# A mixture-of-experts block on eight cores: the chain between attention and experts reordered, and expert weights loaded in halves

### What is the reference?

```python
# x (4, 512, 128), 16 heads of 8, 8 experts of inner size 512, 128 slots per expert
mod = (silu(c) @ wmod).reshape(4, 6, 1, -1)          # sa, ca, ga, sb, cb, gb; |ga|, |gb| at least 0.25
h = layernorm(x) * (1 + ca) + sa
q, k, v = heads(h @ Wq.T), heads(h @ Wk.T), heads(h @ Wv.T)
q, k = rope(q), rope(k)
probs = softmax(causal(q @ k.T * SCALE))
x = x + ga * (merge(probs @ v) @ Wo.T)
h = layernorm(x) * (1 + cb) + sb
affinity = softmax(h @ gate_w.T, axis=-1).transpose(0, 2, 1)   # (b, expert, token)
gating, idx = top_k(affinity, 128)                   # each expert picks its 128 tokens
x_in = h[bidx, idx]
y = (silu(x_in @ w_gate[e].T) * (x_in @ w_up[e].T)) @ w_down[e].T
out = zeros.at[bidx, idx].add(gating * y)
return x + gb * out
```

### Which lines change?

Five things are changed.

- `weigh` goes through the key tiles in the outer loop and waits for the mask only before the diagonal tile; before that it waits for the exponentials.
- Dummy matmuls of 256 columns stand at seven places of the tail (5, 2, 2, 2, 3, 2 and 5 of them), each with a place in the rotation of banks.
- Expert 0's ranks are begun early: the affinities of the first three token tiles are spread, compared and counted before the last tile's logits are taken. Once the last tile's affinity is there, its tile is spread, four comparisons of 128 columns are made, and one column of counts is formed. The five dummies of 512 columns now stand between the spreading and that count.
- One-hot matrices are announced tile by tile, and `gather` waits tile by tile. `turn_halves` and its copy on ScalarE come after the first gather.
- Each expert's weights come as two DMAs of half the columns: the first once unit e is masked, the second once `place_maxima(e + 2)` has read its bank.

```diff
@@ -52,8 +52,11 @@
 
 
 FINISH_AFTER = {1: [("gates", 0)], 3: [("shift", 0)], 4: [("heads", 0)], 5: [("normed", 0)], 6: [("project", 0)],
-                8: [("centred", 0), ("heads", 1)], 9: [("route", 0), ("normed", 1)], 10: [("project", 1)]}
-TAIL = [("heads", 2), ("centred", 1), ("normed", 2), ("route", 1), ("project", 2), ("centred", 2), ("route", 2)]
+                8: [("centred", 0), ("heads", 1)], 9: [("route", 0), ("normed", 1)], 10: [("project", 1), ("warm", 0)]}
+TAIL = [("warm", 1), ("heads", 2), ("centred", 1), ("warm", 2), ("normed", 2), ("route", 1), ("warm", 3), ("project", 2),
+        ("warm", 4), ("spread", 0), ("centred", 2), ("warm", 5), ("route", 2), ("count", 0), ("warm", 6)]
+
+DUMMIES = (5, 2, 2, 2, 3, 2, 5)
 
 ROTATING = 8
 WARM_UP = (0, 0, 5)
@@ -200,6 +203,8 @@
         aff_rows = sb("aff_rows", [E * PARTS, S], BF16)
         beats = sb("beats", [128, 2, T, S], BF16)
         beaten = sb("beaten", [128, E, T])
+        beaten_early = sb("beaten_early", [128, T])
+        fixed_early = sb("fixed_early", [128, T])
         fixed = sb("fixed", [128, E, T])
         rank = sb("rank", [128, E, T])
 
@@ -244,6 +249,7 @@
             "apart", "own_steps", "parts_turned", "aff_rows_ready", "y_steps"))
         aff_spread, beats_ready, counted, rank_steps, onehot_ready = (sem(n) for n in (
             "aff_spread", "beats_ready", "counted", "rank_steps", "onehot_ready"))
+        beats_early, blank_count = sem("beats_early"), sem("blank_count")
         gathered, onehot_turned, gating_summed, gating_ready, x_exp_ready, onehot_t_ready = (sem(n) for n in (
             "gathered", "onehot_turned", "gating_summed", "gating_ready", "x_exp_ready", "onehot_t_ready"))
         gate_full, up_full, silu_done, inner_done = (sem(n) for n in (
@@ -293,7 +299,9 @@
             sp.dma_start(wmod_sb[:, 2 * D:], wmod[:, 2 * D:]).then_inc(in_mod_late, 16)
             for e in range(E):
                 sp.wait_ge(masked, e + 1)
-                sp.dma_start(weights[:, e, :], expert_w[e]).then_inc(in_expert[e], 16)
+                sp.dma_start(weights[:, e, 0:EXPERT_WIDTH // 2], expert_w[e][:, 0:EXPERT_WIDTH // 2]).then_inc(in_expert[e], 16)
+                when_read(sp, "turn", e + 2)
+                sp.dma_start(weights[:, e, EXPERT_WIDTH // 2:], expert_w[e][:, EXPERT_WIDTH // 2:]).then_inc(in_expert[e], 16)
             sp.wait_ge(result_ready, 1)
             sp.dma_start(out.rearrange("n d s -> (n d) s"), result[:, :]).then_inc(out_stored, 16)
             sp.wait_ge(out_stored, 16)
@@ -556,8 +564,6 @@
                 when_read(act, "project", g)
             act.copy(x2_own[:, :, :].rearrange("p c (n d) -> p c n d", n=2),
                      x2[:, :, 0:HALF].rearrange("p (n c) d -> p c n d", n=2)).then_inc(own_ready, 1)
-            act.wait_ge(halves_turned, 1)
-            act.copy(x2_halves[:, :], bank[:, 4, 0:S // 2]).then_inc(halves_ready, 1)
             def take_gathered(e):
                 act.wait_ge(gathered, e + 1)
                 if e >= 2:
@@ -572,6 +578,8 @@
                 act.copy(turned_to, bank[:, 6, 0:S // 2].bitcast(BF16)).then_inc(onehot_t_ready, 1)
 
             take_gathered(0)
+            act.wait_ge(halves_turned, 1)
+            act.copy(x2_halves[:, :], bank[:, 4, 0:S // 2]).then_inc(halves_ready, 1)
             act.wait_ge(parts_turned, 1)
             act.copy(aff_rows[:, :], bank[0:E * PARTS, 7, 0:S // 2].bitcast(BF16)).then_inc(aff_rows_ready, 1)
             for e in range(E):
@@ -700,10 +708,13 @@
                 pairs = UNITS[WEIGHED[w][0]][1][0] // 2
                 for u in units:
                     t, sets = UNITS[u]
-                    pe.wait_ge(masked, u + 1)
-                    for n, j in enumerate(sets):
-                        column = (j // 2 - pairs) * 128
-                        for kt in range(t + 1):
+                    for i in range(RT):
+                        when_read(pe, "exp", u, i)
+                    for kt in range(t + 1):
+                        if kt == t:
+                            pe.wait_ge(masked, u + 1)
+                        for n, j in enumerate(sets):
+                            column = (j // 2 - pairs) * 128
                             for i in range(RT):
                                 at = n * 128 * (t + 1) + kt * 128
                                 last = pe.matmul(bank[rows(i), k, column:column + 128],
@@ -759,7 +770,40 @@
                     for n, t in enumerate(tiles_in(g)):
                         last = pe.matmul(bank[:, k, n * E:(n + 1) * E], x2_turned[:, t, :], gate_scaled[:, :],
                                          start=True, stop=True)
-                last.then_inc(full[k], 1)
+                elif name == "warm":
+
+                    for n in range(DUMMIES[g]):
+                        last = pe.matmul(bank[:, k, 0:256], ident_b[:, :], ident_b[:, :].unsqueeze(1).to_broadcast([128, 2, 128]),
+                                         start=True, stop=True)
+                        if n == 0:
+                            last.then_inc(free[k], 1)
+                elif name == "spread":
+
+                    pe.wait_ge(aff_ready, 2)
+                    for t in range(T - 1):
+                        last = pe.transpose(tiles_of(k)[:, t, :], affinity[:, t, 0:1].to_broadcast([128, 128]), ident[:, :])
+                elif name == "count":
+
+                    pe.wait_ge(consts, 4)
+                    pe.wait_ge(beats_early, 1)
+                    for j in range(T - 1):
+                        count_tile(bank[:, k, j:j + 1], 0, j)
+                if name != "count":
+                    last.then_inc(full[k], 1)
+
+            def count_tile(out_column, e, j):
+
+                for i in range(j + 1):
+                    last = pe.matmul(out_column, beats[:, e % 2, i, (j - i) * 128:(j - i + 1) * 128], ones_b[:, :],
+                                     start=(i == 0), stop=(i == j))
+                return last
+
+            def finish_first_ranks():
+
+                pe.wait_ge(aff_ready, 3)
+                pe.wait_ge(beats_early, 1)
+                pe.transpose(tiles_of(bank_of("spread", 0))[:, T - 1, :], affinity[:, T - 1, 0:1].to_broadcast([128, 128]),
+                             ident[:, :]).then_inc(aff_spread, 1)
 
             pe.wait_ge(in_bits, 16)
             pe.wait_ge(k_sets, 1)
@@ -822,23 +866,20 @@
             def count(e):
 
                 pe.wait_ge(beats_ready, e + 1)
-                if e:
-                    pe.wait_ge(rank_steps, 2 * e)
+                if e >= 2:
+                    pe.wait_ge(rank_steps, 2 * e - 1)
                 for j in range(T):
-                    for i in range(j + 1):
-                        last = pe.matmul(bank[:, 1, j:j + 1],
-                                         beats[:, e % 2, i, (j - i) * 128:(j - i + 1) * 128], ones_b[:, :],
-                                         start=(i == 0), stop=(i == j))
+                    last = count_tile(bank[:, 1, j:j + 1], e, j)
                 last.then_inc(counted, 1)
 
             def gather(e):
 
-                pe.wait_ge(onehot_ready, e + 1)
                 if e == 0:
                     pe.wait_ge(xpart3, 3)
                 if e:
                     pe.wait_ge(x_exp_ready, e)
                 for t in range(T):
+                    pe.wait_ge(onehot_ready, T * e + t + 1)
                     for n in range(PARTS):
                         last = pe.matmul(bank[:, 2, 0:SLOTS], xn_parts[:, t, n, :],
                                          onehot[:, e % 2, t, :], start=(t == 0 and n == 0),
@@ -862,7 +903,7 @@
                 last.then_inc(gating_summed, 1)
 
             def gate(e):
-                pe.wait_ge(in_expert[e], 16)
+                pe.wait_ge(in_expert[e], 32)
                 pe.wait_ge(x_exp_ready, e + 1)
                 if e:
                     pe.wait_ge(silu_done, e)
@@ -915,15 +956,19 @@
                                          start=(e == 0 and n == 0), stop=(e == E - 1))
                 last.then_inc(scattered, 1)
 
+            finish_first_ranks()
+            warm_up(WARM_UP[2], bank_of("warm", 6))
+            pe.wait_ge(beats_ready, 1)
+            count_tile(bank[:, bank_of("count", 0), T - 1:T], 0, T - 1).then_inc(full[bank_of("count", 0)], 1)
+            last_ranks = (bank_of("spread", 0), bank_of("count", 0))
             for k in range(ROTATING):
+                if k not in last_ranks:
+                    pe.wait_ge(free[k], TOTAL[k])
+            spread_affinity(1)
+            for k in last_ranks:
                 pe.wait_ge(free[k], TOTAL[k])
-            pe.wait_ge(aff_ready, 3)
-            spread_affinity(0)
+            gather(0)
             turn_halves()
-            warm_up(WARM_UP[2], 3)
-            count(0)
-            spread_affinity(1)
-            gather(0)
             for e in range(E):
                 gate(e)
                 if e + 1 < E:
@@ -944,6 +989,7 @@
         def _(dve):
 
```

(50 more changed lines are left out.)

### What does the profiler show before the change?

One profiled execution on the slowest core, in us unless ns is written; L12 is line 12 of the kernel. 1 busy time (PEld: TensorE's weight loads), 2 busy tenths in 40 slices (PEclk: granted clock), 3 DMA queues, 4 the chain that ended last, 5 costly groups with the idle time before them and its releaser, 6 DMA issues.

```text
span 123.6 us, 4386 instructions; the slowest of 8 cores (122.3 to 123.6 us)
## 1 busy us (share of the span) xinstructions
PE 103.4 (84%) x1795; PEld 84.6 (68%) x1795; DVE 77.8 (63%) x265; ACT 54.0 (44%) x124; POOL 33.6 (27%) x86
## 2 busy tenths in 40 slices
PE   0389988899999789979993643899999999999971
PEld 0368768778877377766882432558988998999960
DVE  5837496749675385984615152557878879879331
ACT  4534587162755525617468224506324334333410
POOL 6320660321472202041242416400033033033210
PEclk9999999999999999999999655559999999999999
DMA  3880000165227881525000000000000000000001
GB/s 98 213 234 7 0 5 0 21 204 144 73 43 220 260 277 61 149 78 211 5 0 0 0 5 0 0 0 0 5 3 5 0 0 5 0 0 5 0 3 42
DMA packets 2611, 7.35 MB, mean 59 GB/s; under 512 B 416, under 2 KB 928, under 8 KB 2592
## 3 DMA queue, kind: packets, MB, share of 16 engines
q1 hardware_dynamic: 2448, 7.07, 19.2%
q10 hardware_dynamic: 144, 0.01, 0.1%
HBM read 6.95 MB, written 0.13 MB: 57 GB/s over the span
## 4 chain that ended last, share of the span: by engine, by line
PE 70%; DVE 15%; issue 6%; ACT 5%; POOL 1%; DVEq 0%; POOLq 0%; ACTq 0%
PE bank L653 9%; PE bank L634 8%; PE bank L709 7%; PE bank L883 6%; PE bank L871 6%; DVE maxima L1025 6%; PE bank L623 4%; PE bank L843 4%; PE bank L688 3%; PE bank L638 3%; PE bank L913 3%; PE bank L897 3%; PE bank L593 2%; ACT probs L483 2%; PE bank L829 2%
## 5 line engine op out<-in xcount | busy, mean ns | idle before, releaser
L1025 DVE TENSOR_REDUCE maxima<-bank 128x1 f32<-128x384 f32 (+3 forms) x44 | 26.0, 636 | 14.3 <-PE bank L638 14.3
L483 ACT ACTIVATE probs<-bank 128x512 f32<-128x512 f32 (+1 forms) x44 | 21.1, 563 | 15.4 <-PE bank L653 15.4
L348 POOL TENSOR_SCALAR_AFFINE_SELECT probs<-probs 128x512 f32<-128x512 f32 x16 | 9.9, 635 | 37.8 <-ACT probs L483 37.8
L653 PE MATMUL bank<-q_sets,k_kinds 32*128 32x128 f32 x320 | 15.4, 288 | 2.1 <-DVE q_sets L1034 1.1
L1139 DVE SCALAR_TENSOR_TENSOR beats<-bank,affinity,later 128x512 bf16<-128x512 f32 (+3 forms) x32 | 15.7, 546 | 1.4 <-PE bank L804 1.4
L653 PEld LDWEIGHTS bank<-q_sets,k_kinds 32*128 32x128 f32 x320 | 12.7, 185 | 4.5 <-DVE q_sets L1034 2.1
L634 PE MATMUL bank<-k_kinds,q_sets 32*128 32x256 f32 (+3 forms) x128 | 14.8, 450 | 0.3 <-issue 0.2
L709 PE MATMUL bank<-probs,v_sb 128*32 128x128 f32 x320 | 10.3, 274 | 2.2 <-POOL probs L348 2.1
L709 PEld LDWEIGHTS bank<-probs,v_sb 128*32 128x32 f32 x320 | 8.6, 110 | 2.8 <-POOL probs L348 2.2
L566 ACT ACTIVATE x_exp<-bank,modulate 128x128 f32<-128x128 f32 x8 | 3.7, 458 | 15.6 <-PE bank L843 15.6
L420 POOL CAST y_parts<-y 128x64 bf16<-128x64 f32 x7 | 1.7, 236 | 29.8 <-DVE y L1185 29.8
(11 more groups left out here) (140 smaller groups left out, 171.5 us busy)
## 6 DMA issues: line engine op xcount, KB each, us to landing
weights<-in_expert_w SPq DMA_DIRECT2D x8, 640.0 KB, 4.7
rope_sb<-in_rope SPq DMA_DIRECT2D x2, 256.0 KB, 5.6
x_sb<-in_x SPq DMA_DIRECT2D x1, 256.0 KB, 2.7
attn_sb<-in_attn_w SPq DMA_DIRECT2D x1, 256.0 KB, 5.1
wmod_sb<-in_wmod SPq DMA_DIRECT2D x1, 256.0 KB, 6.0
wmod_sb<-in_wmod SPq DMA_DIRECT2D x1, 128.0 KB, 3.5
attn_sb<-in_attn_w SPq DMA_DIRECT2D x1, 128.0 KB, 5.2
out_x<-result SPq DMA_DIRECT2D x1, 128.0 KB, 1.7
```

Source lines behind the costliest of these rows:

```text
L348: last = pool.affine_select(out=w, in_=w, compare_op=ALU.is_ge, fill=0.0, base=0, pattern=[[0, RT], [1, 128]], channel_multiplier=-1)
L483: act.activation(probs[:, u % 4, i, 0:width(u)], bank[:, bank_of("exp", u, i), 0:width(u)], ACT.Exp, scale=SCALE).then_inc(free[bank_of("e ...
L653: last = pe.matmul(at[:, slot, kt * 128:(kt + 1) * 128], k_kinds[rt, j // 2, kt * 128:(kt + 1) * 128], q_sets[rt, j, t * 128:(t + 1) * 128 ...
L1025: dve.tensor_reduce(maxima[:, u % 2, first:first + 120 * (len(sets) - 1) + 1:120], score_bank("max", u, i), AX.X, ALU.max).then_inc(free[b ...
```

### How fast was the old version?

| what | value |
|---|---|
| time, median of 3 (lowest) | 125.69 us (125.54) |
| profiled execution, its own time | 125.38 us |
| its span on the slowest core (all cores) | 123.6 us (122.3 to 123.6) |
| busy TensorE / VectorE / ScalarE / GpSimd | 84% / 63% / 44% / 27% |
| the chain that ended last | TensorE 70%, VectorE 15%, "issue" 6%, ScalarE 5%, GpSimd 1% |
| last `weigh` begins | 68.02 us |
| first `gather` begins | 82.90 us |

### What did the forecast say?

From the end of attention to the first gather, a chain of small steps with nothing bound by throughput; the experts behind bound by TensorE. 0.8 + 3.2 + 0.9 - 0.4 = 4.5 us gained, so 121.2 us, range 119.8 to 123.0.

### Faster or slower?

Change in run time: -3.8%.

| what | before | changed |
|---|---|---|
| time, median | 125.75 us (4 executions) | 120.98 us (4 executions, lowest 120.61) |
| ratio, with its 95% interval | | 0.962 (0.958 to 0.965) |
| profiled execution's own time; span of its slowest core | 125.38; 123.6 us | 121.13; 119.4 us |

The changed kernel is 3.8% faster, 4.8 us, against the 121.2 us that were forecast. A second measurement on another chip gave 0.963 (0.957 to 0.968).

What follows compares the result with a forecast made beforehand.

Steps and rivals of the forecast that it cites:

- The ranks: From spreading the last affinities to the first gather: 5.6 us before, 2.4 us afterwards, so 3.2 us go.
- The clock: TensorE in the tail: dummies fill its gaps; if the clock holds, some six links gain 0.15 us each, 0.9 us.
- The weighing: Last weighing, end of attention: with 24 of 32 matmuls ahead of GpSimd's mask, about 0.8 us go.
- The halved weight loads: Expert weight DMAs: all end before the experts start, so they were given no gain.
- The costs: Tail: early comparisons delaying last logits, dummies before real work, one more copy before expert 0's activation; 0.4 us lost together.

### Why was the prediction right?

The measured 120.98 us lie within 0.3 us of the forecast 121.2, and the gain came mostly from where the prediction put it. The main cause, outright: the serial stretch between the last affinity and the first gather fell from 5.7 us to 2.7 us where TensorE's clock held and to 3.0 us on the mean of the cores, by ranks begun early, by a gather that starts sooner, by the turn of the halves moved out of the way, and by the clock; this is more than half of the 4.8 us gained. All of it reached the end, since the experts' part behind the gather took 40.8 us before and 40.7 us after.

**The ranks, forecast at 3.2 us.** Measured: 3.0 us on cores with the clock at 1.00, 2.7 us on the mean. The size was right, but it is not one cause. With the ranks begun late and the tail's dummies made small the stretch still took only 4.6 us instead of 5.7: these 1.1 us belong to the gather that starts tile by tile and to the turn of the halves that no longer stands in front of the count (the count began 0.92 us after the last comparison before, and 0.06 us after it in that kernel). That the halves would give something here was not in the forecast. With the ranks late and the clock held at 1.00 by more dummies it took 4.0 us: 0.6 us are the clock's, most of it in the four transposes of the affinities, that take 0.62 instead of 1.09 us. The last 1.3 us are the early ranks themselves: four comparisons of 128 columns (1.18 us with their reads) instead of four of up to 512 (1.97), one transpose instead of four, and four counting matmuls instead of ten.

**The clock, forecast at 0.9 us and treated as a term of its own.** This was a weak step. From the last weighing to the last affinity 0.8 us were gained, near the forecast. But the clock cannot be added beside the ranks. With the dummies made small the kernel took 123.3 us, 2.3 us more than the changed kernel. About 1.5 us of this lie within the spans of the cores, where the half clock also lengthens the dummies ahead of the count and delays it by 0.6 us. The other 0.9 us lie outside them (device time less the longest span: 2.4 to 2.8 us, 1.7 to 1.8 in the changed kernel), and no run shows why. With the ranks begun late the kernel took 123.3 us too, with 2.3 us more in the spans, and the granted clock fell on every core although the tail's dummies were all there, because the early transposes and counts had been part of what kept TensorE busy. With both taken away the loss was only 3.1 us (124.1 us), 2.6 us of it in the spans and not the sum, 3.8. With the ranks late and enough dummies the kernel took 122.1 us at a clock of 1.00 on all cores. The early ranks thus help twice, by a shorter path and by filling a gap.

The Trainium skill, on the page "TensorE: Matmul & The Clock Gate", in the section "What's actually happening", says that a gate sets the array's clock by how busy the engine has lately been, with 1.2 and 2.4 GHz as its two states. The traces agree: the granted clock was 0.50 or 1.00 but for stretches with a change in them. The clock did not hold on every core of the changed kernel: in the profiled execution it fell on four of eight for part of the tail, and these took 3.35 to 3.46 us for the stretch of 2.7 us.

**The weighing, forecast at 0.8 us.** Measured: 0.65 us on every core. The last weighing ended 1.93 us after the last exponential before the change and ends 1.28 us after it now. The forecast took 24 of 32 matmuls as hidden behind the mask, which at 1.08 us for 32 gives 0.81; the mask begins beside them and takes 0.64 us, so no more than about that can be saved. With the weighing put back alone the kernel took 122.3 us, 1.3 us more than the changed kernel. The stage grew by the 0.65 us, and the span of the slowest core by about 0.5 us; the rest lies outside the spans (device time less the longest span: 2.6 to 2.8 us, 1.7 to 1.8 in the changed kernel), and no run shows why.

**The halved weight loads, forecast at nothing.** Here the prediction was wrong, and it is the step that failed. It argued that all loads end long before the experts start, so that their form can't matter; that looks only at the wait for the data. In the attention of the kernel before, TensorE stood still inside runs of equal matmuls, waiting for nothing that the profile shows, for 1.5 us on the mean of the cores; in the changed kernel with whole loads one core stood for 2.5 us ahead of the last of eight equal matmuls. With halves alone in the kernel before the standstills fell to 0.6 us and the time to 0.996 (0.993 to 0.999) of it, 0.5 us. With only one expert's weights loaded at all (all eight experts used the first one's, so seven eighths of the weight loads were left out) it was 0.0 us on all cores, and the time 120.05 us, 0.8% of the time of before below the changed kernel on the same chip. That the loads cause the standstills is shown. That they do it by delaying instruction fetches is an inference, and the traces support it in two ways. TensorE was equally far on at 38 us in the changed kernel, in the same with whole loads and in the same with one expert's loads; but the fifth 16 KB instruction packet on queue q8 began at 38.6, 39.3 and 36.8 us in them, on the mean of the cores. And 87 of the 88 standstills over 0.15 us, in ten traces, ended 1.2 to 1.7 us after the end of such a packet, though the packets end 3 to 9 us apart. The trace does not show when a packet was asked for.

The Trainium skill, on the page "DMA: Bandwidth & Descriptors", in the section "Queues, rings and completion order", says that each DMA engine takes its queues in turn and finishes a whole packet of one before it goes to the next. In this kernel instructions do come over queues of their own (14 instruction packets on one queue in the kernel before), so a load would delay them by this rule. The later packets with more load, above, agree with it; no row shows the turns of a single DMA engine.

**The costs, forecast at 0.4 us.** None of them shows. The early comparisons fill a wait of VectorE: the last logits were taken 0.39 us after the start of their routing matmuls, exactly as long as for the tile before. The later copy of the halves on ScalarE cost nothing that shows: the part behind the gather is as long as before.

The sum came out because the term that was left out (0.4 to 0.5 us of attention) and costs that did not arise (0.4 us) about made up for the weighing (0.15 us less than forecast), the ranks (0.5 us less on the mean of the cores) and the rest of the tail (0.1 us less). So the size and the place of the gain were understood, but that the sum met the measured time within 0.3 us is in part luck.

### What carries over to other kernels?

In a chain of small steps, look for the part of the last step's work that needs only the earlier tiles, and put it into the gap where the engines wait for the last tile: it shortens the path and helps to keep TensorE's clock up (here on four of eight cores). Gains by the clock and gains by the path should not be added, but tried with the other one held, here by filling the gap with dummies (4.6 us at half clock, 4.0 at full, 2.7 with the early ranks). And where "issue" idle time stands inside a run of equal matmuls, look at what the DMA queues carry at that time, even if nobody waits for that data, and at when the instruction packets among it end: smaller loads further apart took away more than half of the standstills, and leaving out seven eighths of the loads took away all. Compare the spans of the cores as well as the device time before a difference is put down to a stage: in two kernels here 0.9 to 1.0 us of it lay outside the spans.

### What did the runs show of the hardware that was not expected?

- TensorE's standstills, ahead of which it waited for nothing that the profile shows, followed the weight loads: 1.5 us on the mean of the cores with eight loads of 640 KB, 0.6 us with sixteen of 320 KB, 0.0 us with the weights of one expert only. They lay ahead of the same instruction on several cores, and all but one of 88 ended 1.2 to 1.7 us after the end of a 16 KB instruction packet.
- The device time less the longest span of a core is not the same for every kernel: 1.7 to 1.8 us in the changed kernel, 2.4 to 2.8 us with the dummies small and 2.6 to 2.8 us with the weighing as before, in all four executions of each. The cause is open.
- Whether the granted clock holds differs from core to core in one execution with the same instructions and the same stage lengths: in the changed kernel it stayed at 1.00 in the tail on four cores and fell to 0.50 for a while on the other four. With the ranks late it held on none, and with the ranks late and more dummies on all eight.
